# A graph network of four layers: loops of the third layer skewed by a group, small products packed, three rotating operand buffers

## The edit

All of it lies in the third layer, apart from a row that is loaded earlier.

- First loop: TensorE does the feed-forward products of group g-1 between the products of group g, and the source transposes of group g+1 before its fourth tile. VectorE does the sums and the tail of group g-1 between the tiles of group g, and normalizes the source rows of group g at the group's end, straight from XS2 to T2 (the copy is gone). The last group's feed-forward part moves into the softmax part.
- Feed-forward products: the first writes four tiles to four column strips of a bank (16 products of 32 x 125), and the second runs the tiles in four row strips of the array, each as a product with a row of ones and one with 32 rows. Three tiles go first, the fourth when a bank is free. The row ln1_b + b2 is loaded by two broadcasts in the second layer and added there.
- Buffers: XT2, YT2 and TT2 rotate from group to group (`F2s`); in the second loop T2 has two buffers and XD2 three.
- Residuals: in the first loop VectorE writes residual + ln2_b into T2, so that XS2 is free for the next gather from then on (`shifted`); in the second loop VectorE does the addition, and the product of line 1798, that POOL did.
- The tail is written with scalar_tensor_tensor in two parts (`tail_scale`, `tail_sum`), and the last normalization is done by ScalarE (`act_ln_rows`, with `dve_ln_scale` of VectorE ahead).
- Second loop: segment sums of a group, output products of the one before, feed-forward part of the one before that, tail of the one before that. VectorE normalizes T2 ahead of the feed-forward sums of the other group.
- `dve_boundary_weights` and the boundary columns move ahead of other work in the softmax part.

The core of the diff:

```diff
+        def F2s(g):
+            return (((XT2, YT2, TT2), (TT2, XT2, YT2), (YT2, TT2, XT2))[g % 3] if g < EG else (None, None, TT2))
...
+        def pe_ffn_first(pe, c, TT, done):
...
+            for k in range(KC):
+                for j in range(TG):
+                    i = nc.tensor.matmul(b[32 * j:32 * j + 32, 0:P], wcol(W_L2A + 32 * k, 32),
+                                         TT[:, k, j * P:(j + 1) * P], start=k == 0, stop=k == KC - 1)
...
+        def pe_ffn_second(pe, c, done):
...
+            for js in (range(RN), range(RN, TG)):
+                bs = [r_open(pe, c) for j in js]
+                for b, j in zip(bs, js):
+                    q = 32 * j
+                    nc.tensor.matmul(b[0:P, :], ones[q:q + 1, 0:P], rowv[q:q + 1, R_FFN, :], start=True, stop=False)
+                for b, j in zip(bs, js):
+                    q = 32 * j
+                    nc.tensor.matmul(b[0:P, :], F1T2[q:q + 32, :], w32s[q:q + 32, V_L2B:V_L2B + D], start=False,
+                                     stop=True).then_inc(R_ps, 1)
...
+            def tail_scale(Un, res, shift=True):
+                dve.wait_ge(L_rt, c.ln)
+                nc.vector.reciprocal(lrs, lsr)
+                for j in range(TG):
+                    nc.vector.scalar_tensor_tensor(Un[:, j, :], Un[:, j, :], lmv[:, j, 0:1], row(R_LN2G), ALU.subtract,
+                                                   ALU.mult)
+                if shift:
+                    link(dve, c, nc.vector.tensor_tensor(res, res, spread(row(R_LN2B), TG), ALU.add))
+
+            def tail_sum(Un, res):
+                for j in range(TG):
+                    i = nc.vector.scalar_tensor_tensor(Un[:, j, :], Un[:, j, :], lrs[:, j:j + 1], res[:, j, :], ALU.mult,
+                                                       ALU.add)
+                link(dve, c, i)
+                dve_ln_root(dve, c, Un)
...
+            for g in range(EG):
+                res = XS2[(g - 1) % 2]
+                if g:
+                    if g >= 2:
+                        dve.wait_ge(x3_put, 32 * (g - 1))
+                    ffn_in(T2, U2)
+                tile(g, 0)
+                if g:
+                    ffn_add(U2)
+                    dve_ln_root(dve, c, U2)
+                    nc.vector.tensor_tensor(T2, res, spread(row(R_LN2B), TG), ALU.add).then_inc(shifted, 1)
+                tile(g, 1)
+                if g:
+                    tail_scale(U2, T2, False)
+                tile(g, 2)
+                if g:
+                    dve.wait_ge(shifted, g)
+                    tail_sum(U2, T2)
+                tile(g, 3)
...
+                if g:
+                    dve_ln_scale(dve, c)
+                dve.wait_ge(*x2_s[g].full(16 * TG))
+                dve_ln(dve, c, XS2[g % 2], dst=T2)
```

More of the change, by code:

```diff
@@ L1830, in pe_L2 @@
+                product(Y, WQ, 0)
+                product(X, WV, 0)
+                if g:
+                    pe_ffn_second(pe, c, hidden)
+                for j in range(1, TG):
+                    if j == TG - 1 and g + 1 < EG:
+                        pe.wait_ge(*x2_s[g + 1].full(16 * TG))
+                        pe_transpose_rows(pe, c, XS2[(g + 1) % 2])
+                    product(X, WK, j)
+                    product(Y, WQ, j)
+                    product(X, WV, j)
             pe.wait_ge(e_rdy, 1)
-            for src in (EE, EN):
+            for rows in (EE, EN):
@@ L1979, in dve_L2 @@
             dve_b_evac(dve, c, BF2[:, 0:H], H)
-            for part in range(2, 4):
-                dve_ffn_tail(dve, c, U2, XS2[(EG - 1) % 2], part)
+            dve_boundary_weights(dve, c, Bd[:, :], 0, RD[:, :, Q_DST], None, bd_rdy)
             dve_evac(dve, c, lambda b: nc.vector.reciprocal(
@@ L2017, in dve_L2 @@
[L2017 to L2023 removed]
+            nc.vector.tensor_tensor(S3x[0:P, :, :], spread(ident[0:P, 0:P], ET), b3(RSs[:, :, 1], P),
+                                    ALU.mult).then_inc(s_end, 1)
```

455 lines of the change are left out of this document (237 added, 218 removed).

## What the kernel has to compute

```
q, k, v = h[dst] @ Wq, h[src] @ Wk, h[src] @ Wv        # 8 heads of 64
e       = sum over each head of (q * k) / 8            # one number per edge and head
a       = softmax of e over the edges of one target
h1      = h + segment_sum(a * v, dst) @ Wo
t       = layernorm(h1) * ln1_g + ln1_b
f       = relu(t @ W1 + b1) @ W2 + b2                  # 512 -> 32 -> 512
h2      = layernorm(t + f) * ln2_g + ln2_b
x       = layernorm(x + h2)                            # residual around the layer
```

## Where the time went without the edit

| | |
|---|---|
| median of 3 runs | 3119.29 us (3117.52 to 3121.24) |
| the profiled execution | 3123.35 us, its span 3121.5 us |
| TensorE busy | 2388.7 us (77%) |
| VectorE busy | 1899.9 us (61%) |
| ScalarE busy | 1300.8 us (42%) |
| POOL busy | 1164.3 us (37%) |
| mean granted clock of TensorE | 0.866 of full speed |
| first loop of the third layer | 2062 to 2405 us |
| softmax part | 2405 to 2501 us |
| second loop | 2501 to 2741 us |

### Profiler output for the unedited kernel

How to read it: one execution, slowest core, us unless ns; L and a number is a source line. 1 busy time by engine, 2 the same in 40 slices (tenths; PEclk the granted TensorE clock), 3 DMA queues, 4 the chain that set the end, 5 groups by cost and what they waited for, 6 DMA issues and landing times.

```text
span 3121.5 us, 29317 instructions
## 1 busy us (share of the span) xinstructions
PE 2388.7 (77%) x9340; PEld 1248.1 (40%) x9340; DVE 1899.9 (61%) x3792; ACT 1300.8 (42%) x1935; POOL 1164.3 (37%) x850
## 2 busy tenths in 40 slices
PE   5779999999998448987066766539888777568877
PEld 2445555555555324543021111124443643235455
DVE  3378989889899741235753434545556547737663
ACT  2898888888874311120422322201110012145544
POOL 1354553644648434310625565420220202133322
PEclk8899999999999679999578878769888588779989
DMA  6224333333332144316725545740120101132212
GB/s 200 79 71 119 96 102 117 96 114 108 103 114 73 43 120 136 91 56 184 198 82 153 159 124 151 192 123 0 54 60 18 40 18 48 40 86 69 71 45 56
DMA packets 212498, 297.37 MB, mean 95 GB/s; under 512 B 98571, under 2 KB 98941, under 8 KB 210998
## 3 DMA queue, kind: packets, MB, share of 16 engines
q1 hardware_dynamic: 107436, 213.12, 22.8%
q0 software_dynamic: 104960, 82.99, 10.6%
HBM read 170.88 MB, written 160.48 MB: 106 GB/s over the span
## 4 chain that ended last, share of the span: by engine, by line
PE 39%; DVE 21%; issue 11%; ACT 10%; POOL 9%; DMA 7%; SPq 2%; DVEq 0%; POOLq 0%; ACTq 0%
PE bank L1823 7%; PE bank L847 6%; POOL arena L939 5%; POOL arena L1424 5%; ACT RD L414 3%; PE bank L2249 3%; DVE st L525 3%; PE bank L827 2%; PE bank L289 2%; DMA arena<-y_table,ids 2%; PE bank L290 2%; ACT arena L855 2%; PE bank L2132 2%; ACT arena L467 2%; PE bank L801 1%
## 5 line engine op out<-in xcount | busy, mean ns | idle before, releaser
L939 POOL DMA_INDIRECT arena<-x_table,idd x120 | 156.3, 1303 | 697.7 <-DVE arena L905 317.9
L282 PE MATMUL bank<-arena 128*125 128x512 f32 x640 | 290.4, 608 | 41.0 <-DMA arena<-x_cols 23.1
L847 PE MATMUL bank<-arena 128*125 128x512 f32 x640 | 283.5, 601 | 8.9 <-DVE arena L1343 7.0
L1424 POOL DMA_INDIRECT arena<-y_table,ids x180 | 229.1, 1273 | 162.6 <-DMA y_table<-arena 110.5
L298 PE MATMUL bank<-arena 128*125 128x512 f32 x640 | 278.8, 593 | 1.3 <-ACT arena L391 1.3
L659 POOL TENSOR_TENSOR arena<-arena,rowv 125x512 f32<-125x512 f32 x80 | 106.8, 1367 | 461.7 <-PE bank L290 167.1
L1473 PE MATMUL bank<-arena 125*125 125x512 f32 x360 | 206.2, 705 | 91.5 <-DMA arena<-y_table,ids 88.5
L1633 DVE SCALAR_TENSOR_TENSOR arena<-arena,v,bank 125x512 f32<-125x512 f32 x180 | 134.5, 747 | 202.3 <-PE bank L1473 193.8
L855 ACT ACTIVATE arena<-bank 128x500 f32<-128x500 f32 (+1 forms) x210 | 116.5, 590 | 322.9 <-PE bank L827 233.2
L1525 ACT ACTIVATE bank<-arena 125x512 f32<-125x512 f32 x180 | 107.9, 601 | 283.3 <-DVE arena L1633 278.3
L801 PE MATMUL bank<-ident,arena 125*128 125x125 f32 x640 | 101.8, 326 | 158.6 <-DMA arena<-x_table,idd 106.3
(11 more groups left out here) (390 smaller groups left out, 4997.7 us busy)
## 6 DMA issues: line engine op xcount, KB each, us to landing
y_table<-arena SPq DMA_DIRECT2D x36, 896.0 KB
p_table<-arena SPq DMA_DIRECT2D x25, 896.0 KB
z_table<-arena SPq DMA_DIRECT2D x25, 896.0 KB
x_table<-arena SPq DMA_DIRECT2D x25, 896.0 KB
arena<-x_cols SPq DMA_DIRECT2D x20, 1000.0 KB, 6.1
arena<-x SPq DMA_DIRECT2D x20, 896.0 KB
out<-arena SPq DMA_DIRECT2D x20, 896.0 KB
x_by_src<-arena SPq DMA_DIRECT2D x5, 896.0 KB
```

The lines of the kernel that those rows point to most:

```text
L282: i = nc.tensor.matmul(b[0:P, :], xT[:, k, j * P:(j + 1) * P], W1r[:, k, :], start=k == 0, stop=k == KC - 1)
L847: i = nc.tensor.matmul(b[0:P, 0:n], fT[:, k, j * P:(j + 1) * P], W[:, k, :], start=q * KC + k == 0, stop=q * KC + k == last)
L939: nc.gpsimd.indirect_dma_start(out=dst, out_offset=None, in_=table, in_offset=bass.IndirectOffsetOnAxis(ap=idx, axis=0), bounds_check=limi ...
L1424: nc.gpsimd.indirect_dma_start(out=V1[0:P, t, :], out_offset=None, in_=Yd[i % 2], in_offset=bass.IndirectOffsetOnAxis(ap=ids[:, 2, t:t + 1 ...
```

## A guess before measuring

In the second loop TensorE and VectorE were taken to wait for each other in turn. From 3123.35, −4 (first loop and softmax part), +1 (loads), −28 (second loop) gave 3092.3; the profiled execution being 4.06 above median, 3088, range 3056 to 3110.

## Timing with the edit

Faster: a run takes 1.2% less time than it did.

The changed kernel takes 3080.28 us (median of 4 runs, 3075.20 to 3086.11) beside 3120.26 for the kernel before, a ratio of 0.9878 with a 95% interval of 0.9856 to 0.99: 40 us faster. A second set of runs of the same kernel gave 3079.58 beside 3114.88, 0.9886 (0.9867 to 0.9906). The forecast was 3088, with a range of 3056 to 3110.

The account below looks back on a forecast made before the run.

Parts of the forecast that it names:

- 4 for the softplus and 2.8 for seams: Second loop: some 4 us for the softplus and 2.8 for seams between engines, within the 211.3 us forecast.
- a bank wait above 2 us at the packed products: Sign of being wrong: TensorE waiting over 2 us for a bank at the packed feed-forward products.
- output products above 14 us: Sign of being wrong: second-loop output products taking more than 14 us a group.
- My own circle: Second loop's dependency chain from fourth row tile through norm, sums and products: 30.2 us at full clock, 34.2 at low.
- transposes near 2391: Sign of being right: in the softmax part, E's transposes near 2391 us; before, the transposes needing the scores began at 2404.75.
- 64.9 us a group, against 66.2: First loop's period after the change, including 7.4 us idle behind VectorE's norm and 5.5 for the second packed feed-forward product.
- POOL loses its additions; nothing on the circle waited for them: Second loop: taking the additions off POOL was costed at nothing, its gathers starting no later.
- The scan, 29.4 us by my points: Softmax part: scan's transposes follow VectorE's feed-forward input and four sums, ending near 2421 where they ended at 2422.77.
- None of the three rivals: Clock cases: full clock, 3061, chance 0.2; low in parts of second loop, 3110, 0.12; low throughout, 3155, 0.09.
- the rival of 3155: Second loop at the low clock throughout, TensorE's period 50 us, kernel slower at 3155; chance 0.09.
- The change of tile: First loop: packing changes TensorE's tile four times a group, costed at nothing; a 1.04 us drain each would add 17 us.
- A gather was costed at nothing: First loop: four gathers a block, 1.21 us each, covered by some 30 us; without cover a 3.97 us wait returns per group.

Follow-up runs that it names:

- the experiment: Changed kernel with the second loop back in the order of the kernel before, all else kept: second loop 234.72 us, kernel 3111.39 us (0.9978).
- the early norm and the pairs: Changed kernel, first loop: source norm ahead of the fourth tile, second feed-forward product in two separate pairs, residual moved earlier: 3017.78 us (0.9686).
- The spread tiles: Changed kernel with the second feed-forward product's four tiles put singly behind products of the first loop's second tile: 3096.15 us (0.9924).

## Looking back

### Why the prediction was right, and where it was not

The mechanism was right: the skew of the second loop makes the gain, 30.3 us of it by the experiment, by taking TensorE's wait for the norm off the loop. The second loop was forecast at 211.3 and took 204.4: from the start to the second group's last row tile 54.0 us (52 forecast), three periods 100.5 (101), from there to the store 50.0 (51.5). What was put on top, 4 for the softplus and 2.8 for seams, was not there: VectorE's part of the softplus, two operations of 0.81 and 0.49, lies in the period of 33.9, near the 33.7 that I had without it.

Three terms were mis-sized, and that the sum came near is in part luck, since the errors cancel: against my points the first loop is 10.7 us too long, the scan and weights parts together 6.8 too short, and the second loop 6.9 too short, so that 619.8 stands beside 622.9.

Two things that I had named as signs of being wrong did come, both in the second loop: a bank wait above 2 us at the packed products (4.2 to 4.3 in each period), and output products above 14 us in one group (9.98 + 3.60 + 3.70, behind the low clock). My own circle has the first of them, as the path from the norm over the first sum to the fourth tile, so that sign was badly put. The signs "transposes near 2391" (2393.84) and "second loop not later than 2501" (2491.16) are worth little, because the whole layer began 8.4 us earlier than in the kernel before.

*The first loop, "64.9 us a group, against 66.2".* It is 68.3, so the loop got 8.2 us longer where I had it 2.6 shorter. Idle time (7.39 for 7.4), T2's transposes and the packed blocks were as forecast. The step that failed is the second feed-forward product at 5.5 and all other products at full speed: with the waits I had listed (1.0 each; 0.88 and 0.73 measured) the clock falls a second time. From 2212.11, where the first wait begins, to 2219.42 are 7.31 us, 1.8 above the 5.5, and the products take 45.6 in place of 43.6. I had taken these waits at their own length. The first fall cost the products some 1.0 us (4.54 for the first eight records, 3.53 with the early norm and the pairs), where I had 2.1. So the second fall by itself costs the 4.7 us a group that the experiments gave, and the sum of both misses is 3.8.

*"POOL loses its additions; nothing on the circle waited for them".* For the second loop of before this was right, as the 7.71 us above show: VectorE stood, but off the path, and the loop in the old order is only 4.6 us shorter without POOL's work and with all other parts changed (234.72). What I left out is the weights part, where POOL loses the product of line 1798, which I had not costed: nothing waited for its outcome, but VectorE stood while it ran, on the path. Back on POOL, that operation costs 6.3 us, most of the weights part's 7.0, where I had 3.7. The rows of before hint at it: 19 multiplications of V in 16.41 us are 0.86 each, where the row by line has a median of 0.68 and a longest of 5.56. And the additions would have cost the skewed loop 11.2, which I did not see either. The Trainium skill's "SBUF — State Buffer", in "Who interferes with whom", says that an operation of VectorE with two inputs in SBUF contends with a GpSimd instruction that reads SBUF, that one in a mode that uses two ports contends with GpSimd as well, and that whichever issues first blocks the other for its whole instruction. The 5.05 and 9.90 us above agree in that VectorE stands to the end of POOL's work, to 0.03 us. But it stands through four and eight instructions and not one, and although its row begins 0.1 us ahead of POOL's; in which mode it ran, no row shows.

*The scan, 29.4 us by my points.* It took 25.94. I had the transposes of the scan behind all four feed-forward sums; they come behind TensorE's fourth small tile, which needs the first sum alone, and start at 2415.96, 3.7 us after the end of the scan (2412.31), where I had 6.3.

None of the three rivals, all on the clock, came as put: the second loop's mean clock is 0.77 (0.80 before), and in its periods it falls once, around the 4.2 us wait, as in the forecast's 33.7 us a period. The section "A second HAM failure mode: psum-queue depth-cycling" in "TensorE: Matmul & The Clock Gate" of the Trainium skill, which I had named beside the rival of 3155, tells of short idle moments between groups of products that turn over banks and let the clock swing. The first loop does this, at a smaller price: 4.7 us a group.

The change of tile, which I had costed at nothing, has a small price. In the run with the pairs, 16 full records between two packed blocks take 7.07 us from start to start (2197.77 to 2204.84); 24 between transposes take 10.30 in the changed kernel (2244.78 to 2255.08), or 0.429 each, by which 16 are 6.87. So the two changes cost some 0.2 us, about 0.1 each. The Trainium skill's "TensorEngine Tiling (Array Packing)", in its Key Properties, says that a change of tiling mode drains TensorE; the 0.1 us agrees in kind and is a tenth of the 1.04 that I had named for it, but no run separates a drain from anything else that comes with the change.

A gather was costed at nothing on account of its cover, and that held: no wait for one between the groups of the changed kernel. The spread tiles took the cover away, and the price was 7.90 us, twice the 3.97 that I had named for it.

### What to carry to other kernels

When a wait is taken off a loop's seam, look at what is moved to that seam: here the norm at the group's end cost the loop 41 us, as much as the whole change gained, and ahead of the fourth tile it was hidden. Where small products have to stand among large ones, put them where each finds a free bank and its neighbours are large. And work on POOL that nobody waits for is not free while VectorE is on the path: read VectorE's longest operations, not their mean.

### What the runs showed of the hardware

VectorE's operation on 125 x 4 numbers took 5.05 and 9.90 us in place of 0.17 while POOL ran four and eight tensor operations, and ended with them to 0.03 us. TensorE's granted clock fell to 0.51 after waits of 0.88 and 0.73 us around small products (contractions of 1 and 32 rows), while 0.68 us ahead of the 41.47 us of large products in the earlier trace rows cost nothing in that group. Without a wait, four such tiles in a row still cost 1.7 us of low clock in three groups of four, and in pairs among large products none. Single small tiles on neighbouring row strips overlap by themselves: four took 4.7 us, where one alone takes 1.9. A change between packed and full products cost some 0.1 us.
